# Matmuls with unread results in two of TensorE's waits

**Profiler page.** One profiled execution on the slowest core, in us unless ns is written; L12 is line 12 of the kernel. 1 busy time (PEld: TensorE's weight loads), 2 busy tenths in 40 slices (PEclk: granted clock), 3 DMA queues, 4 the chain that ended last, 5 costly groups with the idle time before them and its releaser, 6 DMA issues. The chain is left out here.

```text
span 790.0 us, 15517 instructions
## 1 busy us (share of the span) xinstructions
PE 684.5 (87%) x6228; PEld 426.2 (54%) x6228; DVE 541.0 (68%) x1048; ACT 481.1 (61%) x654; POOL 98.9 (13%) x167
## 2 busy tenths in 40 slices
PE   5895999999999999999999987279998548859995
PEld 4552455655555555556555555246665435448883
DVE  5696798877788777888886018967765667654223
ACT  3521587777777777777778976367665246541322
POOL 1203400012210032100005201300000020030000
PEclk9987799999999999999999999689999779977998
DMA  8669155335533562365430000060000032000000
GB/s 300 113 99 141 38 76 66 55 48 81 70 42 51 81 81 34 50 81 81 66 78 1 2 2 1 0 227 2 2 2 1 1 128 87 1 15 1 1 1 27
DMA packets 24254, 44.06 MB, mean 56 GB/s; under 512 B 9016, under 2 KB 17464, under 8 KB 21492
## 3 DMA queue, kind: packets, MB, share of 16 engines
q1 hardware_dynamic: 23352, 42.56, 30.2%
q10 hardware_dynamic: 832, 0.53, 0.2%
HBM read 17.13 MB, written 0.52 MB: 22 GB/s over the span
## 5 line engine op out<-in xcount | busy, mean ns | idle before, releaser
L641 DVE TENSOR_REDUCE mx<-ps 128x1 f32<-128x512 f32 x448 | 282.7, 686 | 61.6 <-PE ps L753 60.9
L577 ACT ACTIVATE PT<-ps 128x1024 f32<-128x1024 f32 x256 | 259.9, 1025 | 58.8 <-PE ps L771 58.0
L787 PE MATMUL ps<-PT,Vg 128*32 128x256 f32 x2048 | 160.7, 392 | 0.9 <-issue 0.7
L753 PE MATMUL ps<-stack,QSx 48*128 48x512 f32 x512 | 140.5, 507 | 6.1 <-DVE mx L647 2.9
L771 PE MATMUL ps<-QTx,stack 50*128 50x256 f32 x1024 | 116.0, 289 | 4.8 <-ACT QTx L596 2.5
L771 PEld LDWEIGHTS ps<-QTx,stack 50*128 50x128 f32 x1024 | 104.8, 189 | 21.5 <-ACT PT L577 8.3
L753 PEld LDWEIGHTS ps<-stack,QSx 48*128 48x128 f32 x512 | 55.9, 188 | 106.7 <-DVE mx L641 51.8
L787 PEld LDWEIGHTS ps<-PT,Vg 128*32 128x32 f32 x2048 | 42.3, 108 | 36.7 <-ACT PT L577 2.5
L1292 PE MATMUL ps<-identb,big 128*128 128x128 bf16 x464 | 36.6, 229 | 25.3 <-PEq L1009 14.3
L1521 DVE TENSOR_REDUCE Qg<-ps 128x2 f32<-128x512 f32 x64 | 41.3, 685 | 16.9 <-PE ps L1324 16.4
L1465 ACT ACTIVATE PT<-ps 128x1024 f32<-128x1024 f32 x32 | 32.8, 1026 | 24.8 <-PE ps L1343 24.8
(11 more groups left out here) (284 smaller groups left out, 871.6 us busy)
## 6 DMA issues: line engine op xcount, KB each, us to landing
stack<-kpt SPq DMA_DIRECT2D x168, 128.0 KB, 4.6
ctxn<-in_ctx_dram SPq DMA_DIRECT2D x8, 512.0 KB, 9.9
ctxT<-in_L_ffn_w_dram SPq DMA_DIRECT2D x8, 512.0 KB, 7.6
big<-in_L_ffn_w_dram SPq DMA_DIRECT2D x8, 512.0 KB, 7.4
stack<-kpt SPq DMA_DIRECT2D x48, 64.0 KB, 2.4
kpt<-in_L_attn_Wqkv_w_dram SPq DMA_DIRECT2D x1, 768.0 KB, 4.9
X<-in_x_dram SPq DMA_DIRECT2D x1, 512.0 KB, 4.6
out_dram<-X SPq DMA_DIRECT2D x2, 256.0 KB, 2.1
```

The source lines that it names most:

```text
L577: act.activation(PTs[s % 4], ST[s % 2], ACT.Exp, scale=SCALE).then_inc(s_probs, 1)
L641: dve.tensor_reduce(mx[:, g % 2, u % 8, u // 8:u // 8 + 1], max_bank(n), AX.X, ALU.max).then_inc(s_max_reduced, 1)
L753: pe.matmul(max_bank(n), QSx[t, g % 2, r // 2, :], stack[t, g % 2, r // 4, 512 * c:512 * c + 512], start=True, stop=True).then_inc(s_max_s ...
L787: mm = pe.matmul(ACC[32 * j:32 * j + 32, 0:L], Vg[:, g % 2, v0:v0 + 32], PTs[s % 4][:, L * j:L * j + L], start=(t == 0), stop=(t == SPG - 1))
```

**Starting point.**

| What | Value |
|---|---|
| Time, median of 3 runs | 792.96 us (792.76 to 793.33) |
| The profiled execution: time, span | 792.75 us, 790.0 us |
| TensorE matmuls, busy | 684.5 us, 87% |
| VectorE, busy | 541.0 us, 68% |
| ScalarE, busy | 481.1 us, 61% |
| Mean granted clock, whole span | 0.94 |
| Granted clock 636 to 640, 640 to 644, 644 to 652, 652 to 656, 656 to 660 us | 1.00, 0.54, 0.50, 0.75, 1.00 |
| Granted clock 700 to 704, 704 to 708, 708 to 712, 712 to 716, 716 to 720 us | 1.00, 0.65, 0.50, 0.57, 1.00 |
| Granted clock 720 to 724, 724 to 728, 728 to 732 us | 1.00, 0.71, 0.86 |

**Computes.**

```python
src = x + _gqa(x, qw, qb, kw, kb, vw, vb, ow, ob)   # 16 heads, 4 key heads
src = _rmsnorm(src, norm1_w)
# in _moe: T = 512 rows, 8 experts, the best 2 of each row
logits = x_flat @ gate_w
probs = jax.nn.sigmoid(logits)
_, sel = jax.lax.top_k(probs, TOP_K)
ranks = jnp.take_along_axis(jnp.cumsum(em, axis=0), flat_sel[:, None], axis=1)[:, 0] - 1
valid = ranks < capacity                            # 160 rows for an expert
h = jax.nn.gelu(jnp.einsum('ecd,edf->ecf', padded_x, w1), approximate=False)
src = src + _moe(src, gate_w, w1, w2)
return _rmsnorm(src, norm2_w)
```

**Patch.** Behind the projections, before its block ends, TensorE runs 11 matmuls of the identity (128x128) with 512 columns of `lnT`, into PSUM bank 7; behind the logits it runs 9 of them, into bank 0. All operands are float32. Nothing reads these results, and no other engine waits for them by a semaphore of its own. Both stand in TensorE's stream, so what follows on that engine comes after them.

```diff
@@ -1713,6 +1713,8 @@
                             mm = pe.matmul(ps[:, R, lo:hi], lnT[:, k, P * R:P * R + P], w[:, k, :],
                                            start=(k == 0), stop=(k == KT - 1))
                     mm.then_inc(s5["c_v"], 1)
+                for n in range(11):
+                    pe.matmul(ps[:, 7, :], identf[:, :], lnT[:, 0, :], start=True, stop=True)
 
         attention(False)
 
@@ -2020,6 +2022,8 @@
                             mm = pe.matmul(LG_[R], lnT[:, k, P * R:P * R + P], gate1[:, k, :],
                                            start=(k == 0), stop=(k == KT - 1))
                     mm.then_inc(s7["m_lg"], 1)
+                for n in range(9):
+                    pe.matmul(ps[:, 0, :], identf[:, :], lnT[:, 0, :], start=True, stop=True)
 
                 pe.wait_ge(s7["m_M"], 1)
                 for R in range(RT):
```

**Outcome.** The kernel now needs 0.76% more time.

The changed kernel took 798.91 us (797.63 to 801.32, 6 runs) and the kernel before 793.14 us beside it (792.49 to 793.74, 6 runs): a ratio of 1.0076, 95% interval 1.0059 to 1.0093. It is slower by 5.8 us. The prediction was 794.8 us in a range of 792.2 to 797.0, so the time lies outside it.

The account below looks back on a forecast made before the run. The prediction took other engines to set the two waits, GpSimd last in the first and VectorE's expert choice in the second, with fillers outlasting both. About +1 and +0.8 us gave 794.8 us, range 792.2 to 797.0.

Parts of the forecast that it names:

- The length of a filler: Both waits: one 512-column filler takes 0.86 us, so 11 take 9.4 us and 9 take 7.7 us.
- the block closes 1.7 us late: First wait, behind the last projections: the fillers end at about 644.5, delaying the block's close some 1.7 us.
- a full clock gives 0.5 to 1.0 us back in the attention's start: Behind the first wait: full clock quickens transposes and scores, giving 0.5 to 1.0 us back; net +0.7 to +1.2.
- -0.1 to -0.4 us at full clock: Second wait: fillers end 1.3 us late, first gather takes 3.77 instead of 5.25 us; net -0.1 to -0.4.
- the ranks' matmuls: Behind the second wait: at full clock these matmuls save 0.2 us.
- the clock falls early and slows the fillers: Second wait: some fillers run at 1.7 us each, delay about 3 us, net +1.5; held a little likelier.
- The two waits together: Sum of the net costs at both waits: about +1 us in the first, +0.8 in the second.
- its +1: First wait: net cost of about +1 us, from lateness less what the full clock gives back.
- its +0.8: Second wait: net cost of +0.8 us in the sum, with cases of -0.1 to -0.4 and +1.5.
- The later dip of the clock, near 726, should stay: Behind the first gather: the clock's dip near 726 us remains; no cost or gain entered the sum.

**Why the prediction was wrong.**

The prediction forecast a slower kernel, by 1.8 us; it was slower by 5.8. The main cause of the measured loss is where the low clock lies. The kernel before had much of it in two pauses of TensorE: behind the last projections, until the block ends, and behind the logits, until VectorE has chosen the experts. In the changed kernel the fillers kept the clock up there, and it fell later, on the attention's output projections and on the work from the third gather to the first expert (the experts' rows are gathered in three parts), which TensorE does without a pause. In the trace the output projections lost 0.65 us, the stretch from the third gather to the first expert 0.45, and the first expert 2.7: 3.8 of the 5.2 us that the changed kernel lost from the last projections to its end. In a second trace of it they lost 0.8, 0.3 and 2.8 us, 3.9 of 5.6. The first expert's opening matmuls alone took 4.63 us at a granted clock of 0.50 instead of 2.44 us at 1.00, in both traces. The rest, 1.5 us, is lateness of 3.2 us at the two waits, of which the full clock paid back 1.75.

- The length of a filler, 0.86 us, was right: 11 took 9.61 us and 9 took 7.97 with their tails, and 11 and 9 of them outlasted waits of 7.9 and 6.3 us.
- First wait, forecast: the block closes 1.7 us late. Measured: 1.86 us in both traces and with the 11 alone.
- First wait, forecast: a full clock gives 0.5 to 1.0 us back in the attention's start. Measured: 0.15 us in one trace, -0.11 in the other. The result of VectorE's first maximum came 0.6 us sooner behind the first transposes, but the clock fell within the start of the attention (0.59 in 652 to 656, 0.56 in 656 to 660), some 5 us behind the last filler, and most of the gain was lost again. This term was oversized for fillers that end late; with 8 fillers, which ended inside the wait, the attention took 0.78 us less.
- Second wait, forecast: -0.1 to -0.4 us at full clock. Measured: 1.37 us late and 1.60 us back, so -0.2 (the ranks' matmuls were to save 0.2 us of it and saved 0.04). But the prediction held it a little likelier that the clock falls early and slows the fillers (+1.5 us), and that was wrong for the changed kernel, whose clock was 1.00 from 704 to 728. It was right where the 9 fillers ran without the 11: the clock was 0.60 in 704 to 708, they came 3.06 us late, and the first gather gave 1.56 us back.
- The two waits together were forecast at +1.8 us and came to +1.5. That they are so near is luck: the first cost about 0.7 us more than its +1, and the second about 1.0 less than its +0.8.
- The step that failed: "The later dip of the clock, near 726, should stay", by which nothing behind the first gather was to change, and the lack of any term for the output projections. The prediction put both at nothing; they measured 3.8 us. In the kernel before, the clock fell near 726, with TensorE 0.5 us into the third gather behind 36 records of matmuls with 2 and 1 columns, and it was up again near 729, when that gather ended. In the changed kernel it fell near 731, about 1.3 us into the same gather; the next 24 narrow records, from 733.4 to 735.8, came while it was low, and it rose only near 741, nearly 6 us into the first expert. A fall of the same kind, a little later against the work, cost 3.1 us more.
- All eight traces fit this order. In the six traces of other kernels, the one before among them, this fall came 0.5 to 0.9 us into the third gather and was over before the first expert. In the two traces of the changed kernel it came 1.3 and 1.4 us into it and lasted 10.2 us. That the place of the fall decides is argued from this order; no run moved the fall alone.
- With the 11 alone or the 9 alone the first expert took its 2.44 us. With the lateness made by narrow matmuls instead (2.93 and 2.81 us late) it did too, and the lateness passed whole into the end: +5.9 us from the last projections on. With 8 and 6 fillers, which end inside the waits, the loss was gone (791.51 us, -0.4 us from the projections on), but so was the gather's gain. Each of these is one trace. In the two traces of the changed kernel the first fall lies 0.5 us apart against the same work, no less than what parts the two kinds of fall in the third gather (0.9 and 1.3 us into it), so whether either group alone would always spare the first expert is open.
- The output projections lost 0.5 to 0.8 us in every kernel whose first wait held fillers of 512 columns, the 8 that came in time among them, and within 0.07 us nothing in those without. How that reaches them some 50 us later is not shown.

The Trainium skill, "TensorE: Matmul & The Clock Gate", section "What's actually happening", says that the clock is held low by default, that activity releases it, and that the chip's observation runs on by itself and does not start anew with a kernel. The first half agrees with the trace: the granted clock was 1.00 through the fillers of the changed kernel, and in the kernel before it fell to 0.50 within both pauses. On activity the measurement says more than busy time: TensorE was busy for 4.00 of 4 us in 728 to 732, from 727.97 to 730.0 on records of 2 and 1 columns, and the clock fell near 731 all the same. That the observation does not start with the program fits the two traces of the changed kernel: the first fall came 5.1 us behind the attention's first transposes in one and 5.6 in the other, though the work from the last projections up to these transposes took 10.35 us in both.

**What to carry to other kernels.**

Filler matmuls must end before the wait does: what overhung passed on to the engine's next work in full (1.86 and 1.37 us here), and the full clock gave back 1.60 us in the first gather, where TensorE sets the pace, but only 0.15 us or nothing in the attention's start. Before adding them, look at the work behind the filled wait: in these traces the clock fell again there, behind narrow matmuls or in the next pause. A fall costs nothing as long as TensorE waits; it costs what the low clock outlasts the wait by (the first gather took 5.25 us before, 3.69 after), and in a run of wide matmuls it nearly doubles them (2.44 to 4.63 us). A low clock in a wait can be the cheapest place for it.

**What was not expected of the hardware.**

- TensorE's clock fell while the engine was busy without a pause, in the third gather, behind 36 records of matmuls of 2 and 1 columns, in every trace. The same 36 records stand ahead of the second gather, where it fell in one trace only, that of the kernel with the 9 fillers behind the logits alone (0.73 in 720 to 724). And where the first pause was filled with 70 records of 8 columns, 10.67 us of unbroken work, the clock fell within them (0.78 in 640 to 644, 0.50 in 644 to 648).
- The start of the program varied by over 5 us between runs of these kernels, measured at the last projections (633.13 to 638.70). So a difference of a few us needs a trace cut at a common mark, not medians of few runs alone.
